# A twelve-block decoder on eight cores: butterfly bias as a 129th column, scores over row strips, another order

## The chip, the cores and the metric

The kernel runs as one program on the 8 cores of one Trainium2 chip. The cores share nothing that they wait for: each computes its own part of the batch. Cores 0 to 3 lie on one die, 4 to 7 on the other. The metric is the time of the slowest core for one launch, in microseconds (us), as the median of a few runs.

## The reference, cut to what matters

Four layers, each with three blocks that add to the residual stream `x` (width 128), each behind a layer norm. Two of the blocks matter here beside the attention scores:

```python
# layer 0, third block: the butterfly MLP, 9 stages each way, width 512
h = jnp.einsum('bsd,dh->bsh', x, W_exp) + b_exp
h = butterfly(h, up_weights, D_HIDDEN)              # linear in h
h = jax.nn.gelu(h + up_bias, approximate=False)
h = butterfly(h, down_weights, D_HIDDEN)
y = jnp.einsum('bsh,hd->bsd', h, W_con) + b_con + down_bias

# layer 1, first block: a filter whose phase depends on one number D of ALL of x
D = _fractal_dimension(x)                            # the first 32*32 values count
x1 = ifft(fft(x) * _wave_filter(D, E)).real          # = x @ circ(D)
lat = x1 @ W_el + b_el; ...                          # a 24 bit code is corrected
x  = x1 + corrected @ W_le + b_le

# layer 2, first block: relative attention, 16 heads of 8
AC = einsum('bhid,bhjd->bhij', q + u_bias, k)
BD = _rel_shift(einsum('bhid,hjd->bhij', q + v_bias, rp))
# layer 3, first block: geodesic attention
g_dist = arccos(clip(cos)); attn = (1 + g_dist) ** -3.2; normalised by rows and columns
```

A linear stage of the butterfly acts on the weight `W_exp` and on its bias `b_exp` in the same way, so the kernel multiplies all up stages into the weight and the bias once, and all down stages into `W_con`, instead of running them over the tokens.

## The kernel before, in words

**Work and lanes.** A core holds two lanes of 128 tokens (lanes 0 and 1), and a third lane of 8 tokens (lane 2, the head lane) that runs layer 0 alone: its result (semaphore `x_done2`) is what the number D is computed from, on every core for itself. From D the filter matrix `circ` is made (L1889), and layer 1 of both other lanes waits for that.

**Engines and order.** Each engine (PE is TensorE, PEld its weight loads, DVE VectorE, ACT ScalarE, POOL GpSimd, SP SyncE) runs one list of instructions in program order. The list is woven from generators, one for each lane and some for work shared by the lanes. `ORDER` (L59 to L79) has a string of digits per engine; `interleave` (L94) takes one piece from the generator that each digit names. No planner decides anything at run time; engines meet in semaphores. On TensorE generators 3 to 8 are `up_stages`, `down_stages`, `position_table`, `fractal`, `lift_weights` and `bias_stages`; on VectorE 3 to 9 are the mask, `up_cross`, `down_copies`, `position_table`, `fractal`, `up_bias_cross` and the bias rows; ScalarE has `up_copies`, GpSimd `down_cross` and the lift matrix.

**Banks.** `core` has four score banks, one for each group of four heads; `aside` is a fifth. `Holder` (L103) makes a matmul wait for the last reader of its bank.

**Weight chains.** Seven inner stages of the up chain are matmuls of four 128x128 chunks each into `aside` (L1681, one shared helper), copied back to `w_up` by ScalarE (L1906). Seven down stages go through bank 3 and back to `w_down` by VectorE (L1815). The bias has a chain of its own, with the same 128x128 weights and one moving column per chunk, through bank 2 and back to `up_column` by VectorE (L1803). The last two stages cross chunks: on VectorE for up (L1490, L1493, L1794) and for the bias (L1808, L1809), on GpSimd for down (L1571). Transposes (L1696) bring `w_up` into its form. A float32 matmul stands as two records in the profile.

**Scores.** The 16 heads of 8 lie as 128 partitions. For a group g of four heads the keys are copied four times, each copy with all but one head set to zero: `kX`, four instructions of 128x512, one for each group (`spread_keys`, L1445 on GpSimd, or `mask_keys`, L813 on VectorE). One matmul with all 128 rows then gives the scores of the four heads (L419; L437 for the geodesic block; L409 for the position part, against the table `rel` that `position_table`, L1827, spreads in eight instructions of 128x512; `rel` lies in the memory of `stages`, so it waits for the down and the bias chain). VectorE reduces and subtracts (L832, L833), TensorE transposes (L428), ScalarE takes the exponential (L1202), TensorE multiplies with the values (L445, 32 columns at a time).

**Relative attention** sends the position scores through memory to shift them: write (L1642), read (L1654), and VectorE adds them (L852). `lift_weights` (L1755) multiplies layer 1's code matrices, a shared piece of work. Lines L1838 to L1862 are the steps of D on VectorE. The three-part bias split on VectorE (L1780, L1783) turns the bias rows into bf16 pieces.

## Time and profile before

| what | value |
|---|---|
| median of 3 runs | 345.29 us (343.68 to 345.56) |
| the profiled execution: span of its slowest core, core 5 | 344.3 us |
| spans of the 8 cores in it | 340.1, 340.6, 334.0, 338.9, 336.1, 344.3, 329.3, 329.2 us |
| PE busy | 263.6 us (77%), 1540 records |
| PEld busy | 180.6 us (52%) |
| DVE busy | 190.1 us (55%), 533 instructions |
| ACT busy | 120.8 us (35%) |
| POOL busy | 69.3 us (20%), 100 instructions |
| longest chain | PE 52%, DVE 24%, ACT 9%, DMA 8% |

The profiled execution has no time of its own other than its span; it is read against the runs, of which it lies within 1.0 us of the median. The busy share of an engine is an average over stages with different limits, so none of the shares says by itself what a microsecond of that engine is worth. The clock in the rows below is the granted TensorE clock: 1.00 is 2.4 GHz, 0.50 is 1.2 GHz.

### The profile page before, as it was taken

What the parts mean: (1) busy time and instruction counts of PE and PEld (TensorE: products, weight loads), DVE (VectorE), ACT (ScalarE), POOL (GpSimd) and SP (SyncE); (2) the same over time, 40 slices, a digit from 0 to 9 for tenths busy, and PEclk for the clock granted to TensorE, in tenths of its full rate; (3) what the DMA queues carried; (4) which work ended last, traced back from release to release, by engine and by line L of the source; (5) the groups of instructions that cost most, each with busy time, mean ns of one, the idle gap of its engine ahead of it and who ended that gap; (6) DMA issues with size and microseconds to landing.
All of it is one profiled execution on the core that took longest, in us unless ns stands there. A gap on an engine that the chain in (4) does not pass through costs nothing.

```text
span 344.3 us, 4206 instructions; the slowest of 8 cores (329.2 to 344.3 us)
## 1 busy us (share of the span) xinstructions
PE 263.6 (77%) x1540; PEld 180.6 (52%) x1540; DVE 190.1 (55%) x533; ACT 120.8 (35%) x250; POOL 69.3 (20%) x100
## 2 busy tenths in 40 slices
PE   0899799999797789984991798896567025779995
PEld 0768488966454545533540465453222014569894
DVE  2499934456914558366531968766686525260303
ACT  1115100048571512412320243323258992324140
POOL 4861501000605010515304001440100000110000
PEclk9999855569699959996797599999786655559998
DMA  7999900000000000066058000000000000000000
GB/s 182 309 349 330 319 8 0 2 0 1 0 3 2 2 0 0 2 183 122 1 132 168 6 0 2 0 3 0 1 0 0 0 2 0 0 0 2 1 2 15
DMA packets 11318, 18.50 MB, mean 54 GB/s; under 512 B 561, under 2 KB 9793, under 8 KB 10657
## 3 DMA queue, kind: packets, MB, share of 16 engines
q1 hardware_dynamic: 11298, 18.23, 18.7%
q8 instruction: 12, 0.20, 0.2%
q14 instruction: 8, 0.07, 0.1%
HBM read 14.96 MB, written 3.28 MB: 53 GB/s over the span
## 4 chain that ended last, share of the span: by engine, by line
PE 52%; DVE 24%; ACT 9%; DMA 8%; issue 3%; SPq 2%; POOL 1%; DVEq 0%
PE core L1681 7%; PE own L575 5%; PE core L409 5%; PE core L419 4%; PE own L585 4%; DVE pT L833 4%; PE own L445 4%; DVE hs L832 3%; PE core L428 3%; PE core L1755 3%; DMA bias_rest<-in_biases 3%; DMA shift<-pT 3%; DMA sx<-shift 2%; DVE bias_bf L1780 2%; PE core L437 2%
## 5 line engine op out<-in xcount | busy, mean ns | idle before, releaser
L1438 POOL TENSOR_TENSOR rs<-mv,minus_half 128x1 f32<-128x1 f32 (+1 forms) x27 | 14.7, 551 | 180.3 <-DVE mv L769 180.3
L1445 POOL TENSOR_TENSOR kX<-qk,first 128x512 f32<-128x512 f32 x40 | 42.1, 1081 | 44.4 <-ACT qk L1173 33.3
L419 PE MATMUL core<-kX,qk 128*128 128x512 f32 (+1 forms) x88 | 45.3, 621 | 1.1 <-ACT sx L1202 0.8
L1202 ACT ACTIVATE sx<-core 128x512 f32<-128x512 f32 (+1 forms) x44 | 23.4, 560 | 45.2 <-PE core L428 41.0
L428 PE MATMUL core<-first,pT 128*128 128x128 f32 x160 | 25.3, 296 | 12.0 <-DVE pT L854 8.3
L942 DVE SCALAR_TENSOR_TENSOR x_all<-own,gate,x_all 128x128 f32<-128x128 f32 x48 | 16.7, 348 | 30.1 <-PE own L585 24.5
L428 PEld LDWEIGHTS core<-first,pT 128*128 128x128 f32 x160 | 19.8, 152 | 20.2 <-DVE pT L854 8.9
L445 PE MATMUL own<-sx,v 128*32 128x128 f32 (+1 forms) x416 | 20.3, 293 | 12.5 <-DVE v L1016 12.1
L832 DVE TENSOR_REDUCE hs<-core 128x4 f32<-128x512 f32 (+1 forms) x36 | 22.5, 624 | 10.6 <-PE core L419 10.6
L445 PEld LDWEIGHTS own<-sx,v 128*32 128x32 f32 (+1 forms) x416 | 15.0, 119 | 17.4 <-DVE v L1016 13.4
L419 PEld LDWEIGHTS core<-kX,qk 128*128 128x128 f32 (+1 forms) x88 | 16.5, 202 | 14.4 <-issue 11.6
L833 DVE TENSOR_TENSOR pT<-core,hs 128x512 f32<-128x512 f32 (+1 forms) x36 | 22.5, 625 | 0.6
L355 PE MATMUL own<-first,xn 128*128 128x128 f32 (+1 forms) x24 | 8.5, 364 | 18.4 <-DVE xn L775 10.0
L1418 ACT ACT_TABLE_LOAD x13 | 16.7, 1283 | 10.2 <-PE own L508 8.0
L575 PE MATMUL own<-xnT,later 128*128 128x128 f32 x128 | 17.6, 302 | 1.0 <-DVE x_all L942 0.8
L1161 ACT COPY xnT<-own 128x128 f32<-128x128 f32 (+1 forms) x24 | 6.0, 258 | 33.6 <-PE own L355 33.4
L575 PEld LDWEIGHTS own<-xnT,later 128*128 128x128 f32 x128 | 16.9, 213 | 1.4 <-DVE x_all L942 1.0
L409 PE MATMUL core<-stages,qvT 128*128 128x512 f32 x32 | 16.6, 656 | 1.1 <-ACT sx L1202 0.7
L355 PEld LDWEIGHTS own<-first,xn 128*128 128x128 f32 (+1 forms) x24 | 4.0, 174 | 22.9 <-DVE xn L775 9.9
L1240 ACT ACTIVATE pT<-own 128x512 f32<-128x512 f32 x16 | 9.6, 598 | 15.8 <-PE own L575 15.8
L585 PE MATMUL own<-later,pT 128*128 128x128 f32 x128 | 14.8, 275 | 0.0
L585 PEld LDWEIGHTS own<-later,pT 128*128 128x128 f32 x128 | 14.4, 191 | 0.0
(274 smaller groups left out, 480.3 us busy)
## 6 DMA issues: line engine op xcount, KB each, us to landing
later<-in_later SPq DMA_DIRECT2D x1, 2404.5 KB, 21.0
later<-in_later SPq DMA_DIRECT2D x1, 2244.0 KB, 28.1
stages<-in_stages SPq DMA_DIRECT2D x2, 1024.0 KB, 13.3
later<-in_later SPq DMA_DIRECT2D x1, 2048.0 KB, 33.2
sx<-shift SPq DMA_DIRECT2D x8, 256.0 KB, 4.6
shift<-sx SPq DMA_DIRECT2D x4, 384.0 KB, 4.5
shift<-pT SPq DMA_DIRECT2D x4, 384.0 KB, 4.3
stages<-in_stages SPq DMA_DIRECT2D x2, 512.0 KB, 9.6
```

Source lines behind the costliest of these rows:

```text
L409: nc.tensor.matmul(bank(b), qvT[u][:, later:later + SEQ], head_positions(g, later), start=True, stop=True)\
L419: nc.tensor.matmul(by_head(out, PER_GROUP), qk[u][:, 0:n], masked_keys(u, g), start=mask is None, stop=True)\
L428: last = nc.tensor.transpose(out, rows, ident)
L445: last = nc.tensor.matmul(own[u][rows:rows + 32, t * 128:t * 128 + n], v32[u][0:n, pair, 2 * b:2 * b + 2, :], sx[u][0:n, h * 128:h * 128 + ...
L575: last = nc.tensor.matmul(plane(own[u], c), field("L3_ffn_W1")[:, a:a + 128], xnT[u][:, :], start=True, stop=True)
L585: last = nc.tensor.matmul(plane(own[u], i), plane(pT[u], i * 4 + c), field("L3_ffn_W2")[:, a:a + 128], start=(c == 0), stop=(c == 3))
L832: yield from self.after(nc.vector.tensor_reduce(m, s, AX, ALU.max))
L833: nc.vector.tensor_tensor(group_heads(summed[u], g, n), s, per_head(m, n), ALU.subtract)\
L942: return nc.vector.scalar_tensor_tensor(out=self.x[u], in0=y, scalar=gate[u][:, e:e + 1], in1=self.x[u], op0=ALU.mult, op1=ALU.add)
L1202: nc.scalar.activation(group_heads(sx[u], g, n), group_heads(core, g, n), ACT.Exp, scale=HSCALE)\
L1445: nc.gpsimd.tensor_tensor(masked_keys(u, g), qk[u][:, None, 128:256].to_broadcast([128, PER_GROUP, SEQ]), rows_of_heads(g, SEQ), ALU.mult) ...
L1681: last = nc.tensor.matmul(out[:, at], plane(stage_matrices(i), c), source[:, at], start=True, stop=True)
```

## The change

Four things change together.

The bias chain goes. `w_up` gets a 129th column per chunk that holds `b_exp`, so a stage of the up chain is four matmuls with 129 moving columns, 129 being odd and four of them not fitting one bank: they write two banks, 3 and `aside`. ScalarE copies 516 columns instead of 512, VectorE's cross operations are 516 wide, and the bias is read out of column 129 by one instruction (L1795 of the changed kernel). The down chain moves to bank 2.

Scores run over row strips. `kX` now holds each head in its own partitions once: one 128x512 instruction instead of four, and the matmul of group g takes only its 32 rows (`group_rows(g)`), of keys, of queries and of the position table alike. The table is two instructions instead of eight and has its own memory, without the waits for the two chains.

The order of all five engines' lists is new. Line numbers shift: the score matmul L419 is L421 after, L409 stays, L1681 becomes L1680 (up) and L1687 (down), L1827 becomes L1810.

```diff
+UP_WIDTH = DIM + 1
...
-        "02144323000303011111220050000011011111010000010000111110111110000011111010101",
+        "21014033320341121200511001010110100101100101010",
...
-        next(programs[int(lane)])
+        next(programs[int(lane, 16)])
...
-        rel = stages[:, 0:HEADS * REL]
-        up_mine, up_others = (sb(f"up_{n}", [128, HIDDEN0]) for n in ("mine", "others"))
+        rel = sb("rel", [128, PER_GROUP * REL])
+        up_mine, up_others = (sb(f"up_{n}", [128, CHUNKS * UP_WIDTH]) for n in ("mine", "others"))
+        w_up_rows = up_mine[:, 0:HIDDEN0]
...
-        core = whole.enter_context(nc.psum_tensor("core", [128, 2048], F32))
-        aside = whole.enter_context(nc.psum_tensor("aside", [128, 512], F32))
+        core = whole.enter_context(nc.psum_tensor("core", [128, 2560], F32))
+        aside = core[:, 2048:2560]
+        up_banks = core[:, 1536:2560].rearrange("p (b k) -> p b k", b=2)
...
-        kX = [sb(f"kX{u}", [DIM, HEADS * TOKENS[u]]) for u in LANE_RANGE]
+        kX = [sb(f"kX{u}", [DIM, PER_GROUP * TOKENS[u]]) for u in LANE_RANGE]
...
-        def head_positions(g, later):
-
-            at = (later * GROUPS + g) * 512
-            return rel[:, at:at + 512]
-
-        def masked_keys(u, g):
-            return by_head(kX[u][:, :], HEADS)[:, g * PER_GROUP:g * PER_GROUP + PER_GROUP]
-
-        def rows_of_heads(g, n):
-
-            return head_of[:, g * PER_GROUP:g * PER_GROUP + PER_GROUP, None].to_broadcast([128, PER_GROUP, n])
+        def head_positions(later):
+
+            return rel[:, later * 512:later * 512 + 512]
+
+        def masked_keys(u):
+            return by_head(kX[u][:, :], PER_GROUP)
+
+        def rows_of_heads(n):
+
+            return head_of[:, :, None].to_broadcast([128, PER_GROUP, n])
...
-                nc.tensor.matmul(bank(b), qvT[u][:, later:later + SEQ], head_positions(g, later), start=True, stop=True)\
+                nc.tensor.matmul(bank(b), qvT[u][group_rows(g), later:later + SEQ], head_positions(later)[group_rows(g), :],
+                                 start=True, stop=True)\
...
-                nc.tensor.matmul(by_head(out, PER_GROUP), qk[u][:, 0:n], masked_keys(u, g), start=mask is None, stop=True)\
-                    .then_inc(scores_psum[u], 1)
+                nc.tensor.matmul(by_head(out, PER_GROUP), qk[u][group_rows(g), 0:n], masked_keys(u)[group_rows(g)],
+                                 start=mask is None, stop=True).then_inc(scores_psum[u], 1)
...
-                nc.tensor.matmul(by_head(bank(g), PER_GROUP), qk[u][:, 128:256], masked_keys(u, g), start=True, stop=True)\
-                    .then_inc(scores_psum[u], 1)
+                nc.tensor.matmul(by_head(bank(g), PER_GROUP), qk[u][group_rows(g), 128:256], masked_keys(u)[group_rows(g)],
+                                 start=True, stop=True).then_inc(scores_psum[u], 1)
...
-                for g in range(GROUPS):
-                    nc.vector.tensor_tensor(masked_keys(u, g), keys[:, None, :].to_broadcast([128, PER_GROUP, n]),
-                                            rows_of_heads(g, n), ALU.mult).then_inc(expanded[u], 1)
-                    yield
+                nc.vector.tensor_tensor(masked_keys(u), keys[:, None, :].to_broadcast([128, PER_GROUP, n]),
+                                        rows_of_heads(n), ALU.mult).then_inc(expanded[u], 1)
+                yield
...
                 self.wait(k_ready[u])
-                for g in range(GROUPS):
-                    nc.gpsimd.tensor_tensor(masked_keys(u, g), qk[u][:, None, 128:256].to_broadcast([128, PER_GROUP, SEQ]),
-                                            rows_of_heads(g, SEQ), ALU.mult).then_inc(expanded[u], 1)
-                    yield
+                nc.gpsimd.tensor_tensor(masked_keys(u), qk[u][:, None, 128:256].to_broadcast([128, PER_GROUP, SEQ]),
+                                        rows_of_heads(SEQ), ALU.mult).then_inc(expanded[u], 1)
+                yield
...
-                def chunk_products(out, i, source, width=128):
+                def up_products(i, source):
 
                     for c in range(CHUNKS):
-                        at = slice(c * width, c * width + width)
-                        last = nc.tensor.matmul(out[:, at], plane(stage_matrices(i), c), source[:, at], start=True, stop=True)
+                        half = c % 2 * UP_WIDTH
+                        last = nc.tensor.matmul(up_banks[:, c // 2, half:half + UP_WIDTH], plane(stage_matrices(i), c),
+                                                source[:, c * UP_WIDTH:c * UP_WIDTH + UP_WIDTH], start=True, stop=True)
+                    return last
...
-                        chunk_products(aside, s, w_up if s > 0 else wide_in).then_inc(up_psum, 1)
+                        t.holder.take(3, up_taken, s + 1)
+                        up_products(s, w_up if s > 0 else wide_in).then_inc(up_psum, 1)
                         yield
                     pe.wait_ge(cross_done, 1)
...
-                def bias_stages():
-
-                    for s in range(INNER_STAGES):
-                        if s in stage_in:
-                            pe.wait_ge(stage_in[s], 16)
-                        if s > 0:
-                            pe.wait_ge(bias_taken, s)
-                        t.holder.take(2, bias_taken, s + 1)
-                        chunk_products(bank(2), s, up_now if s > 0 else field("L0_ffn_b_exp"), 1).then_inc(bias_psum, 1)
-                        yield
...
-                    pe.wait_ge(down_taken, INNER_STAGES)
-                    pe.wait_ge(bias_taken, INNER_STAGES)
...
-                def up_bias_cross():
-                    for s in range(INNER_STAGES):
-                        dve.wait_ge(bias_psum, s + 1)
-                        nc.vector.tensor_copy(up_now, bank(2)[:, 0:CHUNKS]).then_inc(bias_taken, 1)
-                        yield
-                    dve.wait_ge(bias_taken, INNER_STAGES)
-                    for s in range(2):
-                        yield from v.after(cross_products(nc.vector, up_now, bias_mine, bias_others, field("up_late"), s))
-                        yield from v.after(nc.vector.tensor_tensor(up_now, bias_mine, bias_others, ALU.add))
-                    nc.vector.tensor_tensor(up_bias[:, :], up_now, field("L0_ffn_up_bias"), ALU.add).then_inc(up_ready, 1)
+                    dve.wait_ge(cross_done, 1)
+                    nc.vector.tensor_tensor(up_bias[:, :], w_up[:, DIM::UP_WIDTH], field("L0_ffn_up_bias"), ALU.add)\
+                        .then_inc(up_ready, 1)
...
-                    dve.wait_ge(down_taken, INNER_STAGES)
-                    dve.wait_ge(bias_taken, INNER_STAGES)
-                    dve.wait_ge(cross_done, 1)
                     dve.wait_ge(rel_psum, 1)
                     for later in range(2):
                         table = bank(2)[:, later * SEQ:later * SEQ + SEQ]
-                        for g in range(GROUPS):
-                            last = nc.vector.tensor_tensor(by_head(head_positions(g, later), PER_GROUP),
-                                                           table[:, None, :].to_broadcast([128, PER_GROUP, SEQ]),
-                                                           rows_of_heads(g, SEQ), ALU.mult)
-                            if later == 0 or g < GROUPS - 1:
-                                yield
+                        last = nc.vector.tensor_tensor(by_head(head_positions(later), PER_GROUP),
+                                                       table[:, None, :].to_broadcast([128, PER_GROUP, SEQ]),
+                                                       rows_of_heads(SEQ), ALU.mult)
+                        if later == 0:
+                            yield
...
-                        nc.scalar.copy(w_up[:, :], aside[:, :]).then_inc(up_taken, 1)
+                        if s < INNER_STAGES:
+                            nc.scalar.copy(by_head(w_up[:, :], 2), up_banks[:, :, 0:2 * UP_WIDTH]).then_inc(up_taken, 1)
+                        else:
+                            nc.scalar.copy(w_up_rows, aside[:, :]).then_inc(up_taken, 1)
...
-        "head_of": (np.arange(DIM)[:, None] // HDIM == np.arange(HEADS)[None, :]),
+        "head_of": (np.arange(DIM)[:, None] // HDIM % PER_GROUP == np.arange(PER_GROUP)[None, :]),
...
-    chunked = w["L0_ffn_W_exp"].reshape(DIM, CHUNKS, 128).transpose(2, 1, 0).reshape(128, -1)
+    with_bias = np.concatenate([w["L0_ffn_W_exp"], w["L0_ffn_b_exp"].reshape(1, -1)], 0)
+    chunked = with_bias.reshape(UP_WIDTH, CHUNKS, 128).transpose(2, 1, 0).reshape(128, -1)
```

TensorE, the stretch of the down chain. Before, its rounds stand between those of the bias chain; the up chain's six last rounds stand before this place, ahead of row 60 of the list:

```order
L1681 MATMUL core<-wide_in,stages 128x128 [waits probs_ready2,stage_in7,down_crossed]
L1681 MATMUL core<-wide_in,stages 128x128 x3
L470 MATMUL own<-first,sx 8x128 [waits act_for_pe2]
L470 MATMUL own<-first,sx 8x128
L1681 MATMUL core<-up_column,stages 128x1 [waits probs_ready2,bias_taken,stage_in1]
L1681 MATMUL core<-up_column,stages 128x1 x3
L1681 MATMUL core<-w_down,stages 128x128 [waits down_taken,stage_in8]
L1681 MATMUL core<-w_down,stages 128x128 x3
```

After, the up chain's rounds stand here, with 129 columns, in turn with the down chain's:

```order
L1687 MATMUL core<-wide_in,stages 128x128 [waits probs_ready2,stage_in7,down_crossed]
L1687 MATMUL core<-wide_in,stages 128x128 x3
L473 MATMUL own<-first,sx 8x128 [waits act_for_pe2]
L473 MATMUL own<-first,sx 8x128
L1680 MATMUL core<-w_up,stages 128x129 [waits up_taken]
L1680 MATMUL core<-w_up,stages 128x129 x3
L490 MATMUL own<-first,att 128x8 [waits att_ready2]
L1687 MATMUL core<-w_down,stages 128x128 [waits down_taken,stage_in8]
L1687 MATMUL core<-w_down,stages 128x128 x3
L494 MATMUL own<-first,attT 8x128 [waits act_for_pe2]
```

The bias rounds (four matmuls of one column) are gone, and the up rounds have moved from the kernel's first stretch into their place; they wait for ScalarE's copy (`up_taken`).

VectorE, between the head lane's last addition and the steps of D. Before, eight instructions of the position table stand behind the first steps of D (two more follow a little later):

```order
L1847 TENSOR_TENSOR fractal_tile<-fractal_tile,first 8x5 [waits dve_step]
L1827 TENSOR_TENSOR stages<-core,first 128x512 [waits cross_done,rel_psum,bias_taken,down_taken]
L1827 TENSOR_TENSOR stages<-core,first 128x512 x3
L880 TENSOR_TENSOR x_all<-x_all,own 128x128 [waits psum_for_dve0]
L1827 TENSOR_TENSOR stages<-core,first 128x512
```

After, there are two in all, at either side of the head lane's last addition (L882 with 8 rows):

```order
L1810 TENSOR_TENSOR rel<-core,first 128x512 [waits rel_psum]
L882 TENSOR_TENSOR x_all<-x_all,own 8x128 [waits psum_for_dve2]
L1821 BN_STATS fractal_tile<-x_all 8x6 [waits x_done2]
L1822 BN_AGGR fractal_tile<-fractal_tile 8x2 [waits dve_step]
L1810 TENSOR_TENSOR rel<-core,first 128x512
L1825 TENSOR_SCALAR fractal_tile<-x_all,fractal_tile 8x128 [waits pool_side]
L882 TENSOR_TENSOR x_all<-x_all,own 128x128 [waits psum_for_dve1]
```

TensorE, relative attention. Before, lane 0's eight position matmuls stand some 40 rows ahead of this place, and lane 1's run among lane 0's value matmuls (L445):

```order
L445 MATMUL own<-sx,v 32x128 [waits probs_ready0]
L445 MATMUL own<-sx,v 32x128 x3
L409 MATMUL core<-stages,qvT 128x512 [waits probs_ready0]
L409 MATMUL core<-stages,qvT 128x512 [waits bd_ready1]
L409 MATMUL core<-stages,qvT 128x512 [waits bd_ready_late1]
L445 MATMUL own<-sx,v 32x128 [waits probs_ready0]
L445 MATMUL own<-sx,v 32x128 x3
L409 MATMUL core<-stages,qvT 128x512 [waits bd_ready1]
L409 MATMUL core<-stages,qvT 128x512 [waits bd_ready_late1]
L419 MATMUL core<-kX,qk 128x512 [waits bd_ready1,expanded1]
```

After, lane 1's eight are followed by lane 0's, with lane 0's projections alone between them:

```order
L409 MATMUL core<-rel,qvT 128x512 [waits probs_ready0] x3
L409 MATMUL core<-rel,qvT 128x512 [waits bd_ready1]
L409 MATMUL core<-rel,qvT 128x512 [waits bd_ready_late1]
L409 MATMUL core<-rel,qvT 128x512 [waits bd_ready1]
L409 MATMUL core<-rel,qvT 128x512 [waits bd_ready_late1]
L355 MATMUL own<-first,xn 128x128 [waits xn_ready0]
L395 MATMUL own<-xnT,later 128x128 [waits act_for_pe0]
L397 MATMUL own<-xnT,later 128x128
L380 MATMUL own<-later,xnT 128x128
L409 MATMUL core<-rel,qvT 128x512 [waits bd_ready1,q_ready0,rel_ready]
L409 MATMUL core<-rel,qvT 128x512 [waits bd_ready_late1]
```

So both lanes send their position scores to memory one after the other, where before lane 1's went when lane 0's had already come back.

## Rows read from the trace of the kernel before

**Rows 1.** Clock and span of two of the eight cores.

```profile
core 5: 344.3 us, clock 0.808
core 6: 329.3 us, clock 0.856
```

**Rows 2.** Page, part 4: shares of the longest chain by engine.

```profile
PE 52%; DVE 24%; ACT 9%; DMA 8%; issue 3%; SPq 2%; POOL 1%; DVEq 0%
```

**Rows 3.** Core 5 by stretch: us, PE, PEld, DVE, ACT, POOL busy, clock, DMA.

```profile
43.00:70.00 27.00, 27.00 (x142) 25.01 (x135) 10.81 (x38) 1.17 (x5) 1.64 (x3) 0.50 0.01 3
140.00:200.00 60.00, 43.28 (x170) 23.00 (x171) 33.12 (x70) 13.83 (x34) 18.37 (x19) 0.80 0.40 88
200.00:243.00 43.00, 36.40 (x283) 22.20 (x277) 29.97 (x90) 14.67 (x36) 10.31 (x12) 1.00 0.00 1
```

**Rows 4.** Core 6, the same view.

```profile
43.00:70.00 27.00, 26.34 (x215) 21.50 (x213) 19.68 (x68) 11.63 (x25) 2.97 (x6) 1.00 0.00 1
```

**Rows 5.** Forms at L1681, core 5: ns minimum, median, maximum; first and last start.

```profile
L1681 PE MATMUL core<-up_column,stages x48: 212/352/373, 46.2 to 67.4; 128*128 128x1 f32 x48
L1681 PE MATMUL core<-w_down,stages x48: 421/421/582, 48.0 to 69.6; 128*128 128x128 f32 x48
```

**Rows 6.** The same, core 6.

```profile
L1681 PE MATMUL core<-w_down,stages x48: 275/275/377, 44.5 to 56.4; 128*128 128x128 f32 x48
```

**Rows 7.** Timeline, VectorE of core 5: start us, us.

```profile
77.47 0.27 DVE L880 TENSOR_TENSOR x_all<-x_all,own 8x128 f32<-8x128 f32 x1 [0.38 <-PE own L363]
```

**Rows 8.** Timeline, VectorE of core 6.

```profile
61.50 0.27 DVE L880 TENSOR_TENSOR x_all<-x_all,own 8x128 f32<-8x128 f32 x1
```

**Rows 9.** Timeline, VectorE and GpSimd of core 5, start of the kernel.

```profile
14.96 7.22 DVE L1780 CAST bias_bf<-bias_rest 96x896 bf16<-96x896 f32 x1 [2.10 <-DMA bias_rest<-in_biases]
23.74 0.61 DVE L1780 CAST bias_bf<-bias_rest 96x896 bf16<-96x896 f32 x1
14.31 3.02 POOL L1445 TENSOR_TENSOR kX<-qk,first 128x512 f32<-128x512 f32 x3
```

**Rows 10.** Page, part 5: busy us, mean ns, idle before and its releaser.

```profile
L832 DVE TENSOR_REDUCE hs<-core 128x4 f32<-128x512 f32 (+1 forms) x36 | 22.5, 624 | 10.6 <-PE core L419 10.6
L419 PEld LDWEIGHTS core<-kX,qk 128*128 128x128 f32 (+1 forms) x88 | 16.5, 202 | 14.4 <-issue 11.6
L1445 POOL TENSOR_TENSOR kX<-qk,first 128x512 f32<-128x512 f32 x40 | 42.1, 1081 | 44.4 <-ACT qk L1173 33.3
```

**Rows 11.** The chain of waits of core 5, up cross: start us, us.

```profile
33.53 1.54 DVE up_mine L1490
35.06 2.36 DVE up_others L1493 x2
37.52 1.35 DVE w_up L1794
41.70 1.12 PE aside L1696 x4
```

**Rows 12.** Forms at L1827, L1755 and L1889, core 5.

```profile
L1827 DVE TENSOR_TENSOR stages<-core,first x8: 669/680/691, 82.1 to 89.6; 128x512 f32<-128x512 f32 x8
L1755 PE MATMUL core<-later,lift x18: 492/595/1221, 79.7 to 102.2; 128*128 128x512 f32 x16, 128*128 128x392 f32 x2
L1889 DVE COPY circ<-core x1: 292/292/292, 95.0 to 95.0; 128x128 f32<-128x128 f32 x1
```

**Rows 13.** The chain of waits of core 5, the second trip through memory.

```profile
178.22 5.02 DMA shift<-pT
183.94 4.30 DMA sx<-shift
```

**Rows 14.** Longest waits of VectorE, core 5: us in total, times, longest.

```profile
DVE pT L852 <- DMA sx<-shift: 8.4, 2, 7.1
```

**Rows 15.** Timeline, ScalarE of core 5.

```profile
265.22 1.28 ACT L1418 ACT_TABLE_LOAD   x1 [0.98 <-DVE sx L994]
```

**Rows 16.** Timeline, weight loads of core 5, a switch to column strips.

```profile
136.80 1.12 PEld L445 LDWEIGHTS own<-sx,v 128*32 128x32 f32 x32 [0.17 <-issue]
```

67 lines of the change are left out of this document (34 added, 33 removed).

## The prediction

> **What bounds the kernel now.** I read the view of the cores first. The time is that of core 5, 344.3 us, while core 6 runs the same program in 329.3 us; its clock is the higher one, 0.856 to 0.808 [rows 1]. The chain of waits is half TensorE, a quarter VectorE and 8% DMA [rows 2]: no single engine bounds it; two lanes take turns on dependent steps. I then cut the span into stretches of the program and compared the two cores. From 43 to 70 us core 5 has TensorE busy without a gap, at clock 0.50, and gets through 142 records; core 6 gets through 215, at clock 1.00 [rows 3, 4]. This is the stretch of the down chain and the bias chain. On core 5 the last six rounds of each go from 46.2 to 69.6 us with a record of the down chain at 421 ns, on core 6 the down rounds from 44.5 to 56.4 at 275 ns [rows 5, 6]. What waits for it: the head lane's last addition comes at 77.47 on core 5 and 61.50 on core 6 [rows 7, 8], 16.0 us apart, and the spans differ by 15.0 [rows 1]. So the whole lead of core 6 is made in this one stretch and kept to the end. Behind it, `circ` is made at 95.0 on core 5 [rows 12], and layer 1 starts there.
>
> **The change part by part** (all on core 5, whose span is 344.3; the median of the runs stands 1.0 above it).
>
> *Bias chain, and where the up chain stands.* Seven rounds of eight one-column records go, six of them in the slow stretch: on core 5 a record of them takes 352 ns against 421 for a full one [rows 5], so a column fewer saves little. But the order puts the up chain's six rounds of 129 columns into the same places, which stood in the first stretch before, under the loads. So the stretch has as many matmuls as before; what is saved is in the first stretch, where TensorE did not set the end: there a CAST of the bias rows takes 7.22 us, from 14.96 to 22.2, while an equal one at 23.74 takes 0.61 [rows 9]. GpSimd is busy through the long one, with `kX` among others (3.02 us for three [rows 9]). After, GpSimd has two `kX` of lane size there instead of several, but the cross products of the down chain too, so I leave the CAST's end at 22 and price a shorter one at 0 to -3 us, 0 taken.
> The walk from there, as an estimate: 10 us for eight pairs of VectorE instructions at 624 ns [rows 10], those of both lanes' first softmax, which now stand together, and 6 for the values and transposes between them: the second up round at 38. Six rounds of up and down: 11.9 us at core 6's rate, 21.6 to 23.4 at core 5's [rows 5, 6]; I take 13 and 22. Small instructions of the head lane between them, 5. That is 56 at the full clock and 65 at half. Then the up cross, which now comes behind the chain where it stood ahead of it: 1.54 + 2.36 + 1.35 = 5.25 us, and the transposes 1.12 [rows 11], together 6.4. I count its two rounds once, since the slow one's length was met beside a busy GpSimd: 62.5 or 71.5. From there to the head lane's addition 7.5, as from the last down round at 69.6 [rows 5] plus 0.4 to 77.47 [rows 7]. That gives 70 at the full clock and 79 at half, against 77.5. What the chip grants there I cannot read from a row of the new order. Core 6 shows that these matmuls can run at the full clock, and one-column records, during which the array does next to nothing, are gone. I take the full clock: **-7.5**; the other end is +1.5.
>
> *The steps of D and layer 1's start.* Of eight position table instructions of 680 ns six go, 4.1 us [rows 12]. They stand in VectorE's list before and between the steps of D, so they held `circ` back. Before, from the addition at 77.47 to `circ` at 95.0 it took 17.5; now 13.4: **-4.1**. Behind `circ` stood five of nine lift matmuls, now two: three pairs of records at 2 x 595 ns or less [rows 12], about 1.05 each with overlap: **-3.2**. And the lanes are level: the other lane's tail of layer 0 came behind `circ` before, some 4 us on the path: **-4**, with 0 as the other end.
>
> *Strips.* A matmul of 32 rows has as many columns to move as one of 128, so its time is taken as the same. What goes is on GpSimd: 30 `kX` instructions of 1081 ns, 32 us, in an engine that idles four fifths of the span. GpSimd waits for the keys, and the scores for GpSimd; a first group could start after one instruction before and can now after one too, so only the later three could be late. I take **-1.7**, between 0 and 30/4 x 1.08 = -8. What the strips add is a change of shape ahead of and behind each run of them. The 68 score and position matmuls (with the cosines) of 32 rows stand in 40 runs. The only such change that the trace shows is to 32-column weights: PEld idles 0.17 us before it [rows 16]. Before a full-height score matmul the idle time with "issue" is 11.6 us over 88 records [rows 10], paid already. Bounds: 0, and 40 x 2 x 0.17 = 13.6. I take **+5**, since most edges lie where PE waits for VectorE anyway. The page "TensorEngine Tiling (Array Packing)" of the Trainium skill, section Key Properties, says that changing the tiling mode drains the engine. By that rule each edge costs the tail of a matmul, and the sum would stand at the upper end of these bounds; the one row here, 0.17 us, is small beside it.
>
> *Relative attention.* Before, the two trips through memory are apart; the second is 5.02 + 4.30 us of DMA with the issues between [rows 13], the first its like, about 10.5 each from the last position score to the addition. Of them VectorE stood 8.4 us idle in all, 7.1 in the second [rows 14], and PE was busy 43.3 of 60 us from 140 to 200 [rows 3]. With both lanes' scores sent back to back the trips overlap and one exposure goes: **-10**, and 0 as the other end, if the work that covered the first trip is now missing beside the second. To this belongs a cost of moving together: where one lane's wait was filled by the other's matmuls, both now reach DVE at once. **+4** over the rest of the kernel, from 0 to +10.
>
> *Geodesic block.* The lanes' logs stand together, so two of four table loads go, 1.28 each, with a wait of 0.98 before one [rows 15], and the cosines wait for one `kX` instead of four. **-4.5**, from -2.6 to -8.
>
> Sum: 344.3 - 7.5 - 4.1 - 3.2 - 4 - 1.7 + 5 - 10 + 4 - 4.5 = 318.3, and 1.0 for the runs: **319 us**.
>
> **Rivals.**
> *A, the clock stays at half in the chain stretch on the slowest core and the new order is worth nothing.* Then the first term is +1.5 and those of balance and the trips are 0, those of lockstep and strips too: 344.3 + 1.5 - 4.1 - 3.2 - 1.7 - 4.5 = 332.3, and 1.0 for the runs: **333**. For it: five of eight cores run slow there, and the same matmuls stand in the same number. Against it: one-column records are gone.
> *B, strips of one run lie beside each other.* If matmuls on different rows of the array run at once, of the 33 that stand in runs of three or more two thirds of some 1.05 us each (the lift matmul's length, also 512 columns) are freed, 23 us, of which half lies on the path: 319 - 11 = **308**. For it: nothing in the rows, since no strip of rows is in them, but the 32-column matmuls take a mean gap far below their length: 32 weight loads in 1.12 us [rows 16]. Against it: VectorE's pairs follow each score at 1.25 us [rows 10] and set the pace of a softmax. The page "TensorE: Matmul & The Clock Gate" of the Trainium skill, section Part 3, has four such tiles at 3.07 times the speed; by that figure, as an estimate, the gain is 33 x 1.05 x (1 - 1/3.07) = 23 us of TensorE time, nearly the same.
> *C, the other side: each change of shape stalls PE.* 80 edges at 0.2 us on the path, a little over the 0.17 of the row, 16 us, or a lower clock from the emptier array; with the clock at half in the chain stretch (+1.5), no gain from the trips, and lockstep from 0 to +10: 344.3 + 16 + 1.5 - 4.1 - 3.2 - 1.7 - 4.5 + 1 = 349.3 before lockstep, up to 359 with it; I write **350**. It decides when an edge costs over about 0.35 us in the mean with the other gains in place, or 0.15 with them gone. Against it: from 200 to 243 us, with column strips throughout, the clock is 1.00 [rows 3].
> *D, nothing:* **345**, gains and costs even.
>
> **How the numbers follow.** Forecast 0.42 (own range 311 to 327), A 0.25, B 0.13, D 0.06, C 0.14. A difference under 0.5% (1.7 us) cannot be told from no change. Faster: forecast, A and B, 0.80. Within it: D, 0.06. Slower: C, 0.14. The range takes in all but C and the far end of B: 303 to 343.
>
> **What would show it.** Chain stretch: the last up and down rounds end by 58 us and `circ` is copied by 86 on the slowest core, with the clock over 0.9 in it, and the cores' spans lie within 8 us; if half, they end at 65 and A is right. Steps of D: 13 to 14 us from addition to `circ`. Strips: starts of two matmuls of one run about 1.05 us apart, as of full height, near zero (B), or an idle PE of over 0.3 us ahead of each run (C). Trips: one wait of VectorE for the read, not two, and 50 us or less for the stretch that took 60. Geodesic: two table loads fewer. The prediction is wrong if the time is over 343, or if it is right through other terms than these, above all if the clock is no higher and the time is.

## The result, and the profile after

The changed kernel takes 368.3 us in the median of 4 runs (367.1 to 371.6), where the kernel before takes 345.4: a ratio of 1.072, with a 95% interval of 1.063 to 1.081. It is slower, outside the predicted range, and on the side of rival C. In some executions one die runs longer at a lower clock than the other: the ratios in this text leave those out, the medians in microseconds hold all executions. The page of its slowest core, core 3, part 1 and the chain by engine:

```profile
PE 296.0 (80%) x1484; PEld 175.7 (48%) x1484; DVE 175.1 (47%) x503; ACT 113.6 (31%) x244; POOL 37.1 (10%) x70
...
PE 66%; DVE 12%; ACT 10%; DMA 4%; issue 3%; SPq 2%; POOL 1%; POOLq 0%; DVEq 0%; ACTq 0%
```

TensorE is busy longer than before (296.0 us against 263.6), though 56 of its records went, and its share of the chain is 66% where it was 52% [rows 2]. VectorE, ScalarE and GpSimd all have less to do. The view of the cores, to be read beside [rows 1]:

```profile
core 0: 351.5 us, clock 0.699
...
core 3: 369.7 us, clock 0.709
...
core 5: 361.2 us, clock 0.679
core 6: 366.9 us, clock 0.670
...
die 0 (median of its cores): 357.8 us, clock 0.699
die 1 (median of its cores): 359.8 us, clock 0.683
```

Before, these clocks were 0.81 to 0.86. About a sixth of the clock is gone on every core. Core 3, the slowest, shows the highest clock, but its clock record begins late: the view gives 1.00 for its first 60 us, while its matmuls up to some 46 us have the lengths that core 5 shows at half the clock (below). Where the clock goes, the windows of core 5 show (columns as in [rows 3]):

```profile
43.00:70.00 27.00, 26.02 (x253) 20.18 (x252) 18.65 (x56) 8.39 (x23) 2.74 (x5) 0.98 0.02 7
...
95.00:140.00 45.00, 40.44 (x166) 17.59 (x164) 23.65 (x73) 9.17 (x23) 2.19 (x4) 0.69 0.00 1
140.00:200.00 60.00, 49.69 (x188) 25.50 (x189) 31.48 (x61) 14.66 (x37) 6.30 (x8) 0.56 0.36 88
200.00:243.00 43.00, 39.49 (x168) 19.95 (x166) 19.91 (x46) 10.08 (x23) 3.27 (x4) 0.58 0.00 1
```

The stretch of the chains, 43 to 70 us, had 0.50 and has 0.98. The stretches with attention in them lost: 140 to 200 from 0.80 to 0.56, 200 to 243 from 1.00 to 0.58. The windows do not hold quite the same work, as each stage comes 5 to 21 us later here, but nothing between 95 and 243 us is above 0.69, where the two rows before had 0.80 and 1.00. The groups of the page tell it by instruction:

```profile
L421 PE MATMUL core<-kX,qk 32*128 32x512 f32 (+1 forms) x88 | 69.0, 1007 | 3.1 <-ACT qk L1182 1.7
L834 DVE TENSOR_REDUCE hs<-core 128x4 f32<-128x512 f32 (+1 forms) x36 | 22.8, 633 | 51.0 <-PE core L421 51.0
...
L430 PE MATMUL core<-first,pT 128*128 128x128 f32 x160 | 38.3, 403 | 4.5 <-DVE pT L856 4.5
...
L421 PEld LDWEIGHTS core<-kX,qk 32*128 32x128 f32 (+1 forms) x88 | 16.9, 276 | 18.2 <-issue 11.6
...
L1446 POOL TENSOR_TENSOR kX<-qk,first 128x512 f32<-128x512 f32 x10 | 10.5, 1052 | 57.8 <-ACT qk L1175 51.2
```

The score matmuls cost 69.0 us where they cost 45.3. L430, the transposes of the scores, is the same 160 instructions as L428 of the kernel before, whose page has

```profile
L419 PE MATMUL core<-kX,qk 128*128 128x512 f32 (+1 forms) x88 | 45.3, 621 | 1.1 <-ACT sx L1202 0.8
...
L428 PE MATMUL core<-first,pT 128*128 128x128 f32 x160 | 25.3, 296 | 12.0 <-DVE pT L854 8.3
```

and went from 25.3 to 38.3 us; their shape and number are the same, so this is put down to the clock. VectorE now waits 51.0 us for scores, where it waited 10.6 [rows 10]. GpSimd's `kX` fell from 42.1 to 10.5 us, as written.

### The profile page after: what moved, and what is told of

The parts are those of the page before. It is cut to its first block, busy times and chain, and to the rows that moved or that the text cites. A ratio compares the mean times of both kernels' runs of the same rounds, so it can differ in the third digit from the quotient of the medians.

```text
span 369.7 us, 3985 instructions; the slowest of 8 cores (351.2 to 369.7 us)
## 1 busy us (share of the span) xinstructions
PE 296.0 (80%) x1484; PEld 175.7 (48%) x1484; DVE 175.1 (47%) x503; ACT 113.6 (31%) x244; POOL 37.1 (10%) x70
## 4 chain that ended last, share of the span: by engine, by line
PE 66%; DVE 12%; ACT 10%; DMA 4%; issue 3%; SPq 2%; POOL 1%; POOLq 0%; DVEq 0%; ACTq 0%
PE core L421 17%; PE core L430 9%; PE own L448 5%; PE own L578 4%; PE own L588 4%; PE core L409 4%; DVE x_all L944 3%; DMA stages<-in_stages 3%; PE core L1680 2%; PE core L420 2%; PE own L570 2%; PE own L355 2%; DMA sx<-shift 1%; PE core L1687 1%; PE core L1750 1%
## 5 line engine op out<-in xcount | busy, mean ns | idle before, releaser
L421 PE MATMUL core<-kX,qk 32*128 32x512 f32 (+1 forms) x88 | 69.0, 1007 | 3.1 <-ACT qk L1182 1.7
L448 PE MATMUL own<-sx,v 128*32 128x128 f32 (+1 forms) x416 | 25.8, 353 | 22.9 <-DVE v L1018 22.9
L430 PE MATMUL core<-first,pT 128*128 128x128 f32 x160 | 38.3, 403 | 4.5 <-DVE pT L856 4.5
L430 PEld LDWEIGHTS core<-first,pT 128*128 128x128 f32 x160 | 29.8, 213 | 25.3 <-issue 18.0
L1204 ACT ACTIVATE sx<-core 128x512 f32<-128x512 f32 (+1 forms) x44 | 24.3, 560 | 49.6 <-PE core L430 49.4
L448 PEld LDWEIGHTS own<-sx,v 128*32 128x32 f32 (+1 forms) x416 | 17.6, 140 | 38.0 <-DVE v L1018 24.9
L421 PEld LDWEIGHTS core<-kX,qk 32*128 32x128 f32 (+1 forms) x88 | 16.9, 276 | 18.2 <-issue 11.6
L355 PE MATMUL own<-first,xn 128*128 128x128 f32 (+1 forms) x24 | 9.3, 398 | 16.4 <-DMA first<-in_first 8.5
L409 PE MATMUL core<-rel,qvT 32*128 32x512 f32 x32 | 17.1, 1102 | 1.3 <-issue 1.3
L1163 ACT COPY xnT<-own 128x128 f32<-128x128 f32 (+1 forms) x24 | 6.1, 260 | 33.5 <-PE own L355 33.5
L1446 POOL TENSOR_TENSOR kX<-qk,first 128x512 f32<-128x512 f32 x10 | 10.5, 1052 | 57.8 <-ACT qk L1175 51.2
L570 PE MATMUL own<-later,xnT 128*128 128x512 f32 x16 | 11.5, 831 | 1.5 <-DVE x_all L944 1.3
## 6 DMA issues: line engine op xcount, KB each, us to landing
stages<-in_stages SPq DMA_DIRECT2D x2, 512.0 KB, 10.6
```

What stands on the lines that cost most here:

```text
L355: nc.tensor.transpose(own[u][:, 0:n], xn[u][0:n, :], ident[0:n, 0:n]).then_inc(xnT_psum[u], 1)
L409: nc.tensor.matmul(bank(b), qvT[u][group_rows(g), later:later + SEQ], head_positions(later)[group_rows(g), :], start=True, stop=True)\
L421: nc.tensor.matmul(by_head(out, PER_GROUP), qk[u][group_rows(g), 0:n], masked_keys(u)[group_rows(g)], start=mask is None, stop=True).then_ ...
L430: last = nc.tensor.transpose(out, rows, ident)
L448: last = nc.tensor.matmul(own[u][rows:rows + 32, t * 128:t * 128 + n], v32[u][0:n, pair, 2 * b:2 * b + 2, :], sx[u][0:n, h * 128:h * 128 + ...
L570: nc.tensor.matmul(own[u][:, :], xnT[u][:, :], field(weight)[:, b * 512:b * 512 + 512], start=True, stop=True).then_inc(h_psum[u], 1)
```

## What a lone strip costs

Core 5 of the kernel after, timeline of TensorE (start us, us): mask matmul (L420) and score matmul (L421) of a group, first at the full clock, further down at half.

```profile
14.49 0.38 PE L420 MATMUL core<-causal_bf,ident_bf 128*128 128x512 bf16 x1
14.80 1.12 PE L421 MATMUL core<-kX,qk 32*128 32x512 f32 x2
15.86 0.39 PE L420 MATMUL core<-causal_bf,ident_bf 128*128 128x512 bf16 x1
...
24.06 0.58 PE L420 MATMUL core<-causal_bf,ident_bf 128*128 128x512 bf16 x1
24.57 2.07 PE L421 MATMUL core<-kX,qk 32*128 32x512 f32 x2
```

From mask to mask it is 1.37 us at the full clock. At 24 us, at half, the pair of strips alone takes 2.07. The weight loads show the edge. On core 5, at the full clock, the next mask's weights are loaded at 15.85, when the pair of strips is all but over (14.80 + 1.12), after 0.76 us without a load. With full rows (run e1, below) they are loaded at 15.66, 0.59 us ahead of the pair's end (15.23 + 1.02), after 0.24:

```profile
15.85 0.10 PEld L420 LDWEIGHTS core<-causal_bf,ident_bf 128*128 128x128 bf16 x1 [0.76 <-issue]
```

```profile
15.66 0.10 PEld L420 LDWEIGHTS core<-causal_bf,ident_bf 128*128 128x128 bf16 x1 [0.24 <-issue]
```

Core 3, the slowest, has the lengths of half the clock before its first strip already. Its first round of the up chain takes 2.06 us, where the same round takes 1.13 on core 5, and it keeps them through all its strips, to about 46 us:

```profile
13.99 2.06 PE L1680 MATMUL core<-wide_in,stages 128*128 128x129 f32 x8 [0.66 <-DMA stages<-in_stages]
...
16.40 2.07 PE L421 MATMUL core<-kX,qk 32*128 32x512 f32 x2
```

Strips, order, the wide up chain or the lanes in step could stand behind the 368 us. Eleven kernels ran to take them apart; a table first. Each ratio is to the kernel before on the same chip; "unmasked" stands for a small `kX` read by all rows, which computes another attention.

| run | order | height of score matmuls | copies of keys | bias chain | us | ratio to before, 95% |
|---|---|---|---|---|---|---|
| before | old | 128 | 4 | own | 345 to 347 | 1 |
| after | new | 32 | 1 | 129th column | 368.3 | 1.072 (1.063 to 1.081) |
| e1 | new | 128 | 1, unmasked | 129th | 327.8 | 0.952 (0.943 to 0.961) |
| e2 | new | 128 | 4 | 129th | 337.0 | 0.980 (0.970 to 0.989) |
| e3 | old | 32 | 1 | own | 384.4 | 1.117 (1.106 to 1.127) |
| e4 | old | 128 | 4 | none | 334.7 | 0.971 (0.962 to 0.981) |
| e5 | new | 64 | 1, unmasked | 129th | 355.7 | 1.023 (1.005 to 1.041) |
| e6 | new | 128, positions 32 | 1, unmasked | 129th | 329.6 | 0.950 (0.938 to 0.961) |
| e8 | new | 128, first layer 32 | 1, unmasked | 129th | 343.8 | 0.990 (0.978 to 1.002) |
| e9 | new | 128 | 1, queries in blocks | 129th | 344.3 | 0.991 (0.986 to 0.997) |
| e10 | new | 128, positions 32 | 4 | 129th | 337.8 | 0.976 (0.958 to 0.995) |
| e11 | old | 128 | 1, unmasked | none | 327.1 | 0.948 (0.933 to 0.962) |
| e12 | old | 128 | 4 | own, 128 wide | 335.8 | 0.972 (0.964 to 0.979) |

## Experiment: all rows in the new order (e1, e2)

```diff
-qk[u][group_rows(g), 0:n], masked_keys(u)[group_rows(g)]
+qk[u][:, 0:n], masked_keys(u)          # likewise cosines and positions
```

> The kernel after, in which the score, cosine and position matmuls read all 128 rows instead of their 32, from the same small kX and table; no instruction is added or taken away. So each score is the sum over the four groups' heads, and the attention computed is another one. Theory S (the strips cost the time: the trace of after has 2.07 us for a pair of records of a lone 32x512 matmul where the kernel before had 1.02 at the full clock and 1.9 at half, and a granted clock of 0.67 to 0.71 in place of 0.81 to 0.86): the clock is back at 0.80 or more and the time is 315 to 330 us. Theory O (the new order costs it: lanes in step leave TensorE waiting, and that brings the clock down): the clock stays under 0.75 and the time is 355 to 370.

327.8 us, and the clock at 0.83 to 0.85. Not an instruction differs from the kernel after but in its rows, so the strips cost 368.3 - 327.8 = 40.5 us, and all else in the change together gains some 17 (ratio 0.952). Theory S holds, O falls. The same group of the first softmax:

```profile
15.01 0.38 PE L420 MATMUL core<-causal_bf,ident_bf 128*128 128x512 bf16 x1
15.23 1.02 PE L421 MATMUL core<-kX,qk 128*128 128x512 f32 x2
16.09 0.38 PE L420 MATMUL core<-causal_bf,ident_bf 128*128 128x512 bf16 x1
```

1.08 us from mask to mask, with 1.02 for the pair. The pair of strips takes 1.12, so 0.1 us of the 0.29 is in the matmul, the rest in the edges.

e2 puts the masked copies of the kernel before back (four `kX` instructions for one, eight for the table), in the new order:

> The kernel after with the masked keys and the table of the kernel before: four kX instructions for each set of scores, eight for the table, all 128 rows in each matmul, in after's order (the four stand where the one stood). It computes the reference. Against the kernel after with all rows and small kX it adds 30 GpSimd instructions of 1.05 us, 9 VectorE ones and 6 of the table. Theory S: 320 to 338 us, at most 10 over the run with all rows and no copies, since three more copies at 1.05 us stand ahead of the last group's score only. Theory O: 355 to 375.

337.0 us: 9.2 more than e1, and some 2% faster than before, with an interval (0.970 to 0.989) clear of 1. The matmuls of full height need the copies; this is what they cost.

## Experiment: strips in the old order (e3)

```diff
-masked_keys(u, g)  # 4 x 128x512, all rows
+masked_keys(u)[group_rows(g)]  # 1 x 128x512, 32 rows; ORDER and bias chain as before
```

> The kernel before, its order and bias chain untouched, with strips alone: small kX in one instruction, a table in two, 32 rows in the score, cosine and position matmuls. Theory S: slower than before, 360 to 380 us, clock about 0.70. Theory O: 335 to 346 us, since only GpSimd and VectorE work goes away.

384.4 us, some 40 more than before (ratio 1.117), although 45 instructions of GpSimd and VectorE went (30 and 15). That is 4 over the range of theory S and far from O's. The strips alone are worse than the whole change: the rest of it makes up for part of them.

## Experiments: the height, the place and the number of strips (e5, e8, e6)

> The kernel after with strips of 64 rows in place of 32 in the score, cosine and position matmuls (the rows of the group and of its neighbour, so each score is a sum over two groups and the attention another one); nothing else differs from the kernel after (368.3 us) or from the run with all 128 rows (327.8 us). Theory C1 (what brings the clock down is how many rows of the array work): halfway, 340 to 355 us, the granted clock between 0.72 and 0.80. Theory C2 (what counts is the change of shape at each lone strip, 0.30 us of standstill at the full clock, whatever the height): 360 to 370 and the clock under 0.72. If 64 rows count as nearly the full height: 327 to 335.

355.7 us with a clock of 0.75 to 0.79: between the two, nearer to the strips of 32, 0.7 over C1's range and 4 under C2's. The edges are the same ones: the group of its first softmax has the cadence of the kernel after.

```profile
15.06 0.38 PE L423 MATMUL core<-causal_bf,ident_bf 128*128 128x512 bf16 x1
15.37 1.12 PE L424 MATMUL core<-kX,qk 64*128 64x512 f32 x2
16.43 0.39 PE L423 MATMUL core<-causal_bf,ident_bf 128*128 128x512 bf16 x1
```

1.37 us again. So at one clock a strip of 64 rows costs what one of 32 costs, and the 12.6 us between the two kernels are put down to the clock. From 25 to 43 us all eight cores of e5 run at 0.98 to 1.00, where in the kernel after cores 1, 5, 6 and 7 are at 0.50 to 0.55. So the clock and C1 (the rows that work) agree, while C2 alone, with the same edges, would have given 360 or more. It is one kernel at one height, and does not say what the chip measures.

e8 has all rows everywhere but in eight score matmuls of the first layer:

```diff
+rows = group_rows(g) if mask is causal_bf and n == SEQ else slice(0, 128)
```

> The kernel after with all 128 rows everywhere (small kX, another attention) but in the first layer's softmax scores of lanes 0 and 1: eight lone strips of 32 rows, between 14 and 45 us. Against 327.8 us. Stall alone: 8 x 0.30 = 2.4 us, 330. With the clock at half from the fourth strip to their end, as in the trace of the kernel after: TensorE is busy all of 20 to 45 us, so 8 to 13 us later at the end of that stretch, 336 to 341.

343.8 us: 16 us for eight matmuls, more than the 8 to 13 expected. From 25 to 43 us four of its cores (0, 2, 4, 7) have a clock of 0.97 or more, the other four 0.50 to 0.57. Core 0 (window of 25 to 45 us, then the copy of `circ`):

```profile
25.00:45.00 20.00, 20.00 (x232) 13.93 (x231) 12.72 (x32) 6.99 (x19) 0.56 (x1) 1.00 0.88 297
...
75.72 0.29 DVE L1873 COPY circ<-core 128x128 f32<-128x128 f32 x1 [0.48 <-PE core L1742]
```

and core 3 of the same execution:

```profile
25.00:45.00 20.00, 20.00 (x82) 10.70 (x82) 7.96 (x16) 4.77 (x10) 0.00 (x0) 0.50 0.89 306
...
89.04 0.29 DVE L1873 COPY circ<-core 128x128 f32<-128x128 f32 x1 [0.48 <-PE core L1742]
```

Same program, same strips; in that window core 0 had the clock at 1.00 and got through 232 records, on core 3 it was 0.50 and 82. In e1 `circ` is copied at 72.1:

```profile
59.98 0.28 DVE L882 TENSOR_TENSOR x_all<-x_all,own 8x128 f32<-8x128 f32 x1 [1.75 <-PE own L363]
...
72.12 0.29 DVE L1872 COPY circ<-core 128x128 f32<-128x128 f32 x1 [0.48 <-PE core L1741]
```

So the eight strips cost 3.6 us on core 0. Of that 8 x 0.29 = 2.3 is the lone strips at the full clock, and the clock has a part in the rest, since it stood at 0.84 from 20 to 22 us and at 0.54 from 22 to 25. Where it stayed down, on core 3, it took another 13.3. The slowest core decides, and pays both.

e6 has strips in the position matmuls alone, which stand in runs.

> The kernel after with all 128 rows in scores and cosines, from the small kX (so another attention is computed), and strips of 32 rows in the 16 position matmuls alone, which stand in runs of 12 and of 4. Against the run with all rows everywhere (327.8 us). If strips of one run lie beside each other and the clock stays: 323 to 327. If the clock falls in that stretch and stays down for a while behind it: 330 to 338, with the granted clock about 0.5 from 120 to 160 us.

329.6 us, 1.8 more than e1: just under the second of the two ranges. The clock is 0.50 on its slowest core from 122 to 136 us and from 136 to 150; the slowest core of e1 has 0.65 and 1.00 there. Here the strips do lie beside each other. All rows (e1, 14 records, clock 0.65 in that stretch), then strips (e6, 13 records, clock 0.50):

```profile
126.85 8.65 PE L409 MATMUL core<-rel,qvT 128*128 128x512 f32 x14
```

```profile
128.30 6.48 PE L409 MATMUL core<-rel,qvT 32*128 32x512 f32 x13
```

8.65 us against 6.48, at a clock that is no higher: 0.50 us per record, where a lone strip at half clock has 1.0. That is rival B's mechanism, and what the page "TensorE: Matmul & The Clock Gate" of the Trainium skill states in its section Part 3 for tiles on different rows. Here it is about twice the rate, not the 3.07 times that the page gives for four tiles; part of the difference are 3.7 us in which TensorE waits for VectorE to empty a bank (L842). In the next run, from 138 us, it is 0.50 us per record with strips and 0.44 with full rows at the full clock: what the overlap gains, the lower clock takes back. In the softmaxes of the first two layers each strip has a mask matmul of full height on both sides, so there was nothing to lie beside. That each such edge stands still agrees with the page "TensorEngine Tiling (Array Packing)", section Key Properties (a change of tiling mode drains the engine): here 0.29 us at the full clock for a lone strip with both its edges, 0.1 of it in the pair itself.

## Experiments: the bias chain (e4, e12)

e4 is the kernel before with the bias chain left out.

> The kernel before without the bias chain: its seven rounds of one-column matmuls, its copies and its cross are left out, so b_exp does not count in the up bias; nothing is put in their place. It gives what a 129th column can save at most in the old order. Prediction's term by term view: on core 5 six rounds of 8 records at 220 ns go from the stretch of 43 to 70 us, 10 us, if nothing fills in; 333 to 338 us. If the down chain's own loop through VectorE sets the pace there: 343 to 346.

334.7 us, some 10 less (ratio 0.971). The gain is not in the number of records alone. Core 5, 43 to 70 us, to be compared with [rows 3]:

```profile
43.00:70.00 27.00, 23.36 (x178) 17.55 (x178) 19.85 (x58) 12.07 (x27) 2.97 (x6) 1.00 0.02 8
```

Clock 1.00 in place of 0.50 (0.89 or more on all eight cores), and TensorE idle for 3.6 us where it was busy throughout. It looks as if the one-column matmuls had kept the engine occupied and the clock down. e12 asks that directly: it keeps the chain, and makes six of its rounds 128 columns wide.

```diff
-chunk_products(bank(2), s, up_now, 1)              # 4 matmuls of 1 column
+chunk_products(bank(2), s, up_others)              # 4 matmuls of 128 columns
```

> The kernel before, in which six of the seven rounds of the bias chain move 128 columns per chunk in place of one (the bias in the first, whatever the up cross left in the others); one copy of four columns is added. It computes the reference, with 24 matmuls made 128 times as wide and nothing taken away. Theory L (a matmul that fills little of the array, by columns as by rows, keeps TensorE busy and takes its clock away): the stretch of 43 to 70 us runs at 0.85 or more on all cores in place of 0.50 to 0.81 on six of them, and the time falls to 333 to 340 us, near the 334.7 of the run without the chain. Rival (the chain costs by its instructions and its round trip through VectorE): 345 to 350, no faster than before.

335.8 us, ratio 0.972 (0.964 to 0.979): ten microseconds faster than before, with more work and nothing removed. Core 5 again, the stretch and the form of the widened matmuls:

```profile
43.00:70.00 27.00, 26.57 (x215) 21.80 (x214) 19.55 (x65) 10.84 (x24) 2.97 (x6) 1.00 0.02 8
```

```profile
L1682 PE MATMUL core<-up_others,stages x48: 275/275/377, 44.6 to 56.6; 128*128 128x128 f32 x48
```

The rounds end at 56.6, where those of one column ended at 67.4 [rows 5], and the clock in this stretch is 0.97 to 1.00 on all eight cores. Theory L holds for the columns, its rival falls. e12 computes the reference and is the fastest such kernel of this study, faster than before and after; e2 (337.0) and e10 (337.8) overlap with it.

## Experiments: order, copies, and two tries for a better kernel (e11, e9, e10)

> The order of the kernel before, small kX and table, matmuls of all 128 rows (so each score is a sum over four groups and the attention another one), and no bias chain (b_exp does not count in the up bias). Beside the run with all rows in the new order (327.8 us) it differs by the order and by the 129th column alone; beside the run without bias chain (334.7) by the copies alone. If the new order is worth the 18 us that the prediction gave to level lanes, D and the trips (with 4 back for lanes in step): 338 to 345. If the order is worth nothing and the gain of the run with all rows came from the bias chain and the copies: 326 to 331.

327.1 us beside the 327.8 of e1: the new order, with the 129th column and a table in its own memory, is worth nothing. The 129th column can hide little in this, as its records take the 275 ns of 128 columns. e2 beside e4, both with the copies, says the same: 337.0 and 334.7. Milestones on core 0 of both (the head lane's last addition, `circ`, first and last position matmul, first projection of layer 3, first expert):

| kernel | head lane's addition | circ | first position score | last | L3 projection | first expert |
|---|---|---|---|---|---|---|
| e11, old order | 56.5 | 72.7 | 118.4 | 154.4 | 221.2 | 285.2 |
| e1, new order | 60.0 | 72.1 | 123.1 | 143.0 | 222.4 | 285.3 |

With lanes in step the first lane reaches relative attention 5 us later and the second 11 earlier, and at the next milestone both kernels are level. The waits for the trip through memory, e1 and then e11:

```profile
DVE pT L854 <- DMA sx<-shift: 10.2, 2, 7.0
```

```profile
DVE pT L854 <- DMA sx<-shift: 10.4, 2, 7.4
```

Two waits and 10 us in both. The trips overlap in the new order, and VectorE waits as long as before; that the work that covered one is gone too is the likely reason.

Between e11 and e4 stand the copies alone: 7.6 us (9.2 between e1 and e2).

e9 tried to save them: queries written into four blocks over zeros, one packed `kX`.

> A version that computes the reference: the kernel after with one packed kX as it has, but matmuls of all 128 rows, whose other rows are silenced on the query side: the queries are written by ScalarE (VectorE in the first layer) into four blocks that hold only the group's 32 rows, on a background of zeros written once. So no masked copies of the keys: one kX of 1.05 us as in the kernel after, and three short instructions more for each set of queries. The table lies in the memory of the stages again. If the full height is all that counts: near the 327.8 of the run with all rows and no copies, 328 to 332. If the copies' cost of 9 us (337.0 with masked keys) comes with any extra step between projection and scores: 333 to 338.

344.3 us, above both ranges. ScalarE writes four blocks where it wrote one tile, each at 0.36 us (0.27 where no bias is added from memory), between the projection and the scores:

```profile
L1191 ACT ACTIVATE qX<-own,later 32x128 f32<-32x128 f32 x24 | 8.6, 358 | 0.6 <-PE own L394 0.2
```

That is 0.8 to 1.1 us more for each of twelve sets of queries, and the first position matmul comes at 127.5 on core 0 where it came at 123.1. That explains a part of the 16.5 us over e1; the rest is open.

> Computes the reference: the run with masked keys in the new order (337.0 us), whose position table is the packed one of two instructions and whose position matmuls are strips of 32 rows, in their runs of 12 and 4. Six table instructions of 0.68 us go, which stood among the steps of D: circ was made at 76.5 us there and at 72.1 in the run with the small table. Strips in runs cost 1.8 us (329.6 against 327.8). So 333 to 336 us if both add up; 337 to 339 if the 4 us at circ are given back later.

337.8 us, as e2. `circ` comes 1.1 to 2.2 us earlier than in e2 on five cores and 2 later on the other three (core 0: 78.8 against 76.5), so at most half of the 4.4 between e2 and e1 is in the six table instructions. A part of it is in the copies. While GpSimd writes `kX`, instructions of VectorE among the steps of D take about 1.0 us each, as the last scaling does in e2 (core 0) against e1 (core 0):

```profile
72.83 4.04 POOL L1447 TENSOR_TENSOR kX<-qk,first 128x512 f32<-128x512 f32 x4
...
74.92 1.03 DVE L1873 TENSOR_SCALAR fractal_tile<-first,fractal_tile 128x128 f32<-128x128 f32 x1
```

```profile
71.22 0.29 DVE L1868 TENSOR_SCALAR fractal_tile<-first,fractal_tile 128x128 f32<-128x128 f32 x1
```

## Why the prediction was wrong, step by step

*The strips.* "+5, from 0 to 13.6" measured +40.5. This is the step that failed. Its price for the edges was not what failed: a lone strip costs 0.29 us with both edges at the full clock, and the prediction's upper bound had 2 x 0.17 = 0.34 for each run. By that, 40 runs are 11.6 us at the full clock, within its bound of 13.6. That most edges would lie where TensorE waits for VectorE did not hold, as VectorE waits 51.0 us for scores. The time of a matmul "as many columns, so the same" holds (1.12 against 1.02 us) only at one clock, and the clock was put at nothing in this term. By the 11.6, an estimate, the greater part of the 40.5 is the clock's. The prediction dismissed it with the window of 200 to 243 us, where column strips ran at 1.00 [rows 3]; that window says nothing of row strips, and with them it fell to 0.58.

*Rival C* named both halves of the mechanism and priced only one: 16 us for edges, and for the clock just the chain stretch. Its strips fell short by 24.5 us, since the low clock reaches every matmul of the attention stretches, as L430's 13 us more show. Its other terms add up to -12.0, where all else in the change gained some 17. So its 350 was too low by only 18, and in part by luck.

*Chain stretch, -7.5.* The clock there did go to full, and the rounds ran at the rate taken for core 6. But the walk put the second up round at 38 on the slowest core; it started at 52.6 on core 3 (and at 37.3 on core 0), behind a first softmax with strips at the lengths of half the clock:

```profile
L1680 PE MATMUL core<-w_up,stages x48: 272/275/378, 52.6 to 67.0; 128*128 128x129 f32 x48
...
L1687 PE MATMUL core<-w_down,stages x48: 275/275/377, 58.2 to 70.9; 128*128 128x128 f32 x48
...
80.45 0.28 DVE L882 TENSOR_TENSOR x_all<-x_all,own 8x128 f32<-8x128 f32 x1 [3.15 <-PE own L363]
...
92.58 0.29 DVE L1872 COPY circ<-core 128x128 f32<-128x128 f32 x1 [0.48 <-PE core L1741]
```

So `circ` is copied at 92.6 there, not at 86. With full rows it is at 72.1, far below the 83 of the walk; there the second up round starts at 33.5 (core 0), not 38. The CAST of the bias rows, left at 7.22 us in the walk, takes 0.83 in e1, so the walk began too late as well. The reason given, that one-column records would be gone, was right; e12 shows it.

*Steps of D, 13.4 us:* 12.1 (80.45 to 92.58), right in size. Fewer table instructions alone do not give it, though: e10 has two and takes 15.5 to 16.4, beside the copies, and e11, with two in the old order, takes 16.1. And what e1 gains there on e11 (12.1 against 16.1) it has lost before, since its head lane's addition comes 3.4 us later. *Lift matmuls and level lanes, -7.2; trips, -10; in step, +4; geodesic, -4.5:* together they should have been the order's worth, some -18. e11 against e1 measures it, beside the 129th column, as +0.7. The trips overlap but the wait stays; the table loads went (7 in the kernel, from 13) and from the L3 projection to the first expert it takes 62.9 us in e1 and 64.0 in e11. Each was worked out on one lane's path. The milestones show that the gains were gone at the next point where both lanes are counted; which wait took back which gain is not shown.

*Copies, -1.7:* -7.6 to -9.2, at the far bound of -8 or past it. *Bias chain, 0 beside the clock term of -7.5:* some -10 in the old order, both together.

From run to run the steps are: before 345, bias chain -10, copies -8, which is e11's 327; the order nothing; strips +40.5, which is 368. As a chain of differences this closes by itself. e3 is a test of it: 345 - 8 + 40.5 would be some 378, and it took 384.4, so in the old order the strips cost some 6 us more.

## What to carry to other kernels

Look at the granted clock before counting busy time: a matmul that uses one column, or a quarter of the rows, costs little by itself and can bring the clock to half for the full ones around it. Here the kernel ran 10 us faster with six rounds made 128 times wider. Where work on part of the array saves copies elsewhere, weigh it against the clock of the whole stretch, and test it with all else equal (here, the same instructions on all rows, with another result). Some 18 us of gains from a new order, each worked out on one lane, came to nothing here: follow one path with both lanes in it before counting any.

## What was not expected of the hardware

With the same eight strips the clock stays at half on some cores and is back within 4 us on another, in one execution of one program, and 13 us of the slowest core hang on it. How far a strip's clock cost goes back to its rows, as e5 speaks for, and how far to its standstill, was tried at one height only.

The CAST of the bias rows, 7.22 us before [rows 9], takes 7.11 in e4, with masked copies on GpSimd in the old order; 1.68 in e11, with small ones; and 0.92 in e2, in the new order with all the copies beside it. In the kernel after it is 0.92 too (core 3).

```profile
16.08 7.11 DVE L1768 CAST bias_bf<-bias_rest 96x896 bf16<-96x896 f32 x1 [2.21 <-DMA bias_rest<-in_biases]
```

```profile
16.69 1.68 DVE L1770 CAST bias_bf<-bias_rest 96x896 bf16<-96x896 f32 x1 [3.49 <-DMA bias_rest<-in_biases]
```

```profile
15.90 0.92 DVE L1777 CAST bias_bf<-bias_rest 96x896 bf16<-96x896 f32 x1 [0.46 <-DMA bias_rest<-in_biases]
```

In e2 GpSimd writes `kX` from 13.12 to 17.7 us, so its being busy is not enough to stretch the CAST. What is enough stays open.
